# A Mamba scan that adds its chunks to the residual tensor itself, ahead of the second normalization

## The chip, the core and the metric

The kernel runs on one core of one Trainium2 chip. The metric is the device time of one execution in microseconds (us). The core's engines are TensorE (PE; its weight loads are PEld), VectorE (DVE), ScalarE (ACT), GpSimd (POOL) and SyncE (SP); an engine's DMA issues stand under its name with a q (SPq, ACTq). Each engine works through its own list of instructions in order and waits on semaphores.

## The reference

The input is `x`, 4 images of 64x64 pixels with 128 channels: B = 4 sequences of T = 4096 tokens of 128 numbers. What is computed, cut to what matters here:

```python
x = _L0_conv_ref(x, ...)                     # convolutions and attention
t = _to_tokens(x)                            # (4, 4096, 128)
t = t + _L1_attn_ref(_ln_t(t), ...)          # two Mamba scans:
#   h_f = _mamba3(x, fwd_...)
#   h_b = _mamba3(x[:, ::-1, :], bwd_...)[:, ::-1, :]
#   return h_f + h_b
t = t + _L1_ffn_ref(_ln_t(t), ...)           # spectral filters

def _ln_t(v, eps=1e-5):
    m = jnp.mean(v, axis=-1, keepdims=True)
    s = jnp.var(v, axis=-1, keepdims=True)
    return (v - m) / jnp.sqrt(s + eps)
```

## The kernel before

Every tensor between two stages lies in DRAM as 128 channels (partitions) by N = 16384 tokens, float32, 8 MB. The stages follow each other: `conv_block`, `attention` (writes the residual `t0`), `layer_norm` "ln1" (reads `t0`, writes `hn1`), `mamba` (`mamba_steps`, then `mamba_scan`), `layer_norm` "ln2", `spectral`. Each stage begins when the one before has ended on all engines. The trace leaves numbers in names out: `t` stands for `t0` and `t1`, `hn` for `hn1` and `hn2`.

**The scan.** `mamba_scan` runs the forward direction (d = 0) and the backward one (d = 1) in turns. A direction has NCH = 32 chunks of CH = 128 tokens of all 4 sequences, a 128x512 tile. A chunk goes through three parts, one after the other: *coming* (load `xin`, split into the two halves of `xc`, project, evacuate to `raw` and `acc`), *front* (convolution taps, decays `L`, weights) and *back* (output `y`, its gates, its norm, the product with `out_proj`, the result `ob`). Each engine's program is a chain of halves, `half(front, back, coming)`, and a half handles three neighbouring chunks at once: its back is of one direction, its front of the other, its coming of the first again. There are 62 halves that hold all three, and a few at either end that hold fewer. The order of work in a half is written out by hand, on each engine for itself; what one engine needs of another is a semaphore of a `Signal` (`now`: the producer has done it for this chunk; `before`: the reader of the last chunk is through).

What matters of a half, with its lines:

- VectorE: `taps` (L1465), three passes over the tiles 0 and 1 of `acc` (six instructions, of the coming chunk), then `decayed` for one half of `y` (L1501), the three taps of tile 2 (front), `add_chunk` (L1509, y += PSUM), `decayed`, `add_chunk`, the gate `zs`, the state (L1516), and the `silus` (L1479: `xs`, `bs`, `cs`). Taps and silus are `scalar_tensor_tensor` with two tensors in SBUF; the others take one tensor from PSUM.
- GpSimd: `copy_in` of the coming chunk (L1130 cast, L73 `low_part`), `decayed_state` of the back chunk (L1144, writes `stmp`), its two `gates` (L1162, y *= zs), `halo` of the front chunk (L1138, a copy of 36 columns), the `norms` (L1168, L1171) and `into_state` (L1153, twice).
- ScalarE: tanhs, exponentials `L` (L1379), `squares` (L1395, after each gate), norms (L1401), two evacuations `yt` (L1408), the raws of tiles 0 and 1 of the coming chunk (L1365, L1366), then `result` (L1414, PSUM to `ob`; L1416 stores `ob` into `h_forward` or `h_backward`), the raws of tile 2, and `b_tokens` (L1389).
- TensorE: the decay products (L1228, L1233) of the front in two pairs, the gates' product, the back's products (L1270, L1284, L1288, L1297), projections (L67), transposes (L1261, L1306) and the output (L1313).
- SyncE: in a loop over chunks, `xin` and the decay rows `rc` of each direction.

Before the loop a constant mask is loaded into `cm` and cast to `cmb`.

**The norm.** `layer_norm` takes a list of addends. It works on tiles of 4 x 512 tokens, 8 of them, double-buffered: SP loads the addends (1 MB each), VectorE adds them up (L141), TensorE takes the mean with a matrix of 1/128 (L174), VectorE centres (L145), ScalarE squares (L190), TensorE takes the variance (L178), ScalarE makes the inverse root with Ln (L197) and Exp (L200), VectorE scales (L151), ScalarE stores `y` (L202) and, for ln2, the sum (L192). ln1 has one addend; ln2 has three, `t0`, `h_forward` and `h_backward`, and its sum goes to `t1`, the residual that `spectral` reads:

```python
layer_norm(nc, sems, "ln2", [t0, hf, hb], t1, hn2, g["c_mean"])
spectral(nc, sems, g, hn2, t1, out)
```

## Time and profile before

| what | us |
|---|---|
| median of 3 runs (lowest, highest) | 5122.24 (5112.1, 5129.14) |
| the profiled execution | 5110.01 |
| its span, first to last instruction | 5107.3 |
| convolutions and attention, to 1469.66 | 1469.66 |
| ln1, 1469.66 to 1592.00 | 122.34 |
| `mamba_steps`, to the scan's loads at 1711 | 119 |
| the scan, 1711 to 3134 | 1423 |
| ln2, 3134.25 to 3276.96 | 142.71 |
| `spectral`, from 3276.96 | 1830 |

| engine, busy share | whole span | scan, 1800 to 3080 |
|---|---|---|
| PE | 86% | 96% |
| DVE | 55% | 87% |
| ACT | 46% | 73% |
| POOL | 19% | 48% |

The stage lengths are read from the first instruction of each stage in the timeline. A busy share says how full an engine is and not who sets the pace; for that the waits of one half of the scan are followed below. In the timeline a row is one instruction or a run of the same, with its start, its length, the engine, the line, output<-inputs, shapes and count; the bracket behind it is the idle time of the engine ahead of it and what ended it. Starts of neighbouring DVE rows overlap their predecessor's end a little, since the engine takes the next instruction while the last drains.

### The profile page before, as it was taken

The page shows a single profiled execution, that of the slowest core. Times are in us where ns is not written, and L with a number is a line of the kernel's source. Part 1 is how long each engine was busy: PE and PEld are TensorE (multiplying, and loading weights), DVE is VectorE, ACT ScalarE, POOL GpSimd, SP SyncE. Part 2 cuts the span into 40 slices and gives each one's busy share as a digit, 9 for nine tenths or more (in the row PEclk, how much of TensorE's full clock was granted, in tenths as well). Part 3 has the DMA queues.
Part 4 walks back from the last instruction along what each step waited for, and adds up shares of the span by engine and source line. Part 5 has one row for each costly group of instructions (what it writes and reads, how often), then busy time and mean ns, then how long its engine had stood idle before and what let it go on. Part 6 is the DMA issues. An engine that isn't in the chain of part 4 may idle for free. (4 is left out here: it accounts for less than half of the span.)

```text
span 5107.3 us, 111249 instructions
## 1 busy us (share of the span) xinstructions
PE 4393.9 (86%) x41797; PEld 3086.1 (60%) x41980; DVE 2820.4 (55%) x4166; ACT 2335.4 (46%) x5018; POOL 983.5 (19%) x902
## 2 busy tenths in 40 slices
PE   7999967888866699999999996415999999999979
PEld 6777732222225477777777774213878787878865
DVE  2111056665421588888888885422655555555634
ACT  1111013554553477777777774402545444444520
POOL 2110012102000344444444441010000000000000
PEclk9999967998986799999999997657989899888979
DMA  1000011111123100000000003777333333233368
GB/s 51 29 33 16 10 43 50 38 38 50 50 84 125 30 26 28 28 26 27 28 28 28 28 24 148 268 112 217 78 82 82 82 75 89 73 87 76 87 142 234
DMA packets 350732, 364.06 MB, mean 71 GB/s; under 512 B 162160, under 2 KB 297456, under 8 KB 336432
## 3 DMA queue, kind: packets, MB, share of 16 engines
q1 hardware_dynamic: 290896, 236.78, 17.0%
q0 software_dynamic: 12480, 55.32, 4.4%
q10 hardware_dynamic: 47040, 67.12, 3.6%
q8 instruction: 276, 4.52, 0.4%
q14 instruction: 40, 0.33, 0.0%
HBM read 214.85 MB, written 139.98 MB: 69 GB/s over the span
## 5 line engine op out<-in xcount | busy, mean ns | idle before, releaser
L2159 DVE COPY cv_gm<-cv_pf 128x512 f32<-128x512 f32 x1024 | 664.6, 686 | 418.3 <-PE cv_pf L2079 417.6
L2195 ACT ACTIVATE cv_gm<-cv_pf 128x512 f32<-128x512 f32 x1024 | 562.9, 597 | 505.6 <-PE cv_pf L2079 504.7
L2079 PE MATMUL cv_pf<-cv_ph,st_mt 64*128 64x128 f32 x8192 | 620.1, 295 | 41.9 <-issue 41.7
L2079 PEld LDWEIGHTS cv_pf<-cv_ph,st_mt 64*128 64x128 f32 x8192 | 547.0, 204 | 158.2 <-issue 91.6
L2100 PE MATMUL cv_py<-cv_gm,cv_ux 128*32 128x128 f32 x16384 | 610.8, 292 | 12.3 <-issue 10.8
L1465 DVE SCALAR_TENSOR_TENSOR mm_acc<-mm_raw,mm_cw,mm_acc 128x512 f32<-128x512 f32 x576 | 488.2, 890 | 76.3 <-ACT mm_acc L1366 71.5
L2100 PEld LDWEIGHTS cv_py<-cv_gm,cv_ux 128*32 128x32 f32 x16384 | 451.8, 116 | 65.0 <-issue 21.0
L714 ACT ACTIVATE att_e<-att_sc 128x512 f32<-128x512 f32 (+1 forms) x576 | 303.9, 559 | 331.7 <-PE att_sc L601 176.2
L794 DVE TENSOR_REDUCE att_mp<-att_pu 128x1 f32<-128x512 f32 (+2 forms) x576 | 344.5, 640 | 166.4 <-PE att_pu L688 78.6
L2040 POOL DMA_DIRECT2D y_prod<-cv_yp x64 | 56.7, 887 | 1459.8 <-DVE cv_yp L2167 1459.8
L688 PE MATMUL att_pu<-att_ks,att_qs 128*128 128x512 bf16 (+3 forms) x541 | 222.7, 422 | 69.4 <-DVE att_mp L794 57.8
L1162 POOL TENSOR_TENSOR mm_y<-mm_y,mm_zs 128x512 f32<-128x512 f32 x128 | 162.7, 1271 | 549.4 <-DVE mm_y L1509 549.3
L67 PE MATMUL conv_p<-conv_xp,conv_w 128*128 128x512 f32 x864 | 211.3, 406 | 30.0 <-DVE conv_xp L73 26.7
L601 PE MATMUL att_sc<-att_qs,att_ks 128*128 128x512 bf16 (+3 forms) x555 | 201.6, 374 | 39.8 <-ACT att_e L714 27.6
L688 PEld LDWEIGHTS att_pu<-att_ks,att_qs 128*128 128x128 bf16 x576 | 57.9, 103 | 293.8 <-DVE att_mp L794 248.8
L67 PE MATMUL conv_pa<-conv_c,conv_w 128*128 128x512 f32 x864 | 211.5, 401 | 0.0
L67 PE MATMUL conv_pb<-conv_c,conv_w 128*128 128x512 f32 x864 | 211.5, 401 | 0.0
L67 PEld LDWEIGHTS conv_p<-conv_xp,conv_w 128*128 128x128 f32 x864 | 165.8, 192 | 74.7 <-issue 26.7
L383 DVE SCALAR_TENSOR_TENSOR conv_co<-conv_pa,conv_bias,conv_sg 128x512 f32<-128x512 f32 x32 | 24.0, 751 | 322.8 <-ACT conv_sg L332 318.6
L1384 ACT ACTIVATE mm_th<-mm_acc 128x512 f32<-128x512 f32 x192 | 120.4, 627 | 159.2 <-DVE mm_acc L1465 159.2
L67 PEld LDWEIGHTS conv_pa<-conv_c,conv_w 128*128 128x128 f32 x864 | 162.7, 188 | 43.7
L67 PEld LDWEIGHTS conv_pb<-conv_c,conv_w 128*128 128x128 f32 x864 | 162.6, 188 | 43.6
(263 smaller groups left out, 7971.0 us busy)
## 6 DMA issues: line engine op xcount, KB each, us to landing
y_prod<-cv_yp POOLq DMA_DIRECT2D x64, 512.0 KB, 4.0
cv_yr<-y_prod SPq DMA_DIRECT2D x256, 128.0 KB, 3.2
ln_x<-t SPq DMA_DIRECT2D x16, 1024.0 KB, 4.8
hn<-ln_y ACTq DMA_DIRECT2D x16, 1024.0 KB, 4.6
mm_xin<-hn SPq DMA_DIRECT2D x64, 256.0 KB, 3.1
u<-dft_uo SPq DMA_DIRECT2D x16, 1024.0 KB, 4.6
cv_u<-u SPq DMA_DIRECT2D x128, 128.0 KB, 3.0
z_hat<-cv_zo SPq DMA_DIRECT2D x64, 256.0 KB, 3.6
```

The costliest lines, as they stand in the source:

```text
L67: mm = pe.matmul(out, stationary[a], moving[b], start=start and n == 0, stop=stop and n == 2, **kw)
L601: mm = pe.matmul(sc[:, i % NS, c0:], ks[:, b % 2, kt * P:(kt + 1) * P], qs[:, b % 2, G * BANK + c0:(G + 1) * BANK], start=True, stop=not diag)
L688: mm = pe.matmul(pu[:, u % 2, 0:wid], qs[:, m % 2, i * P:(i + 1) * P], ks[:, m % 2, k * BANK:k * BANK + wid], start=True, stop=not diag, s ...
L714: act.activation(e[:, i % NE, c0:], sc[:, i % NS, c0:], ACT.Exp, scale=1.0 / float(np.sqrt(P // 8))).then_inc(exped, 1)
L794: v.tensor_reduce(mp[:, i, k:k + 1], pu[:, u % 2, 0:wid], AX.X, ALU.max).then_inc(maxed, 1)
L1162: pool.tensor_tensor(t["y"][:, sl], t["y"][:, sl], t["zs"][:, sl], ALU.mult).then_inc(S["gate"].sem, 1)
L1384: act.activation(t["th"][:, k], t["acc"][:, k], ACT.Tanh).then_inc(S["th"].sem, 1)
L1465: v.scalar_tensor_tensor(t["acc"][:, k], t["raw"][:, k, :, i:i + CH], t["cw"][:, k, i:i + 1], t["acc"][:, k], ALU.mult, ALU.add).then_inc( ...
L2079: mm = pe.matmul(pf[:, n % 2, r, x * P:(x + 1) * P], mt[rows, par, half, 4 * n + x, :], ph[rows, k, par * P:(par + 1) * P], start=True, st ...
L2100: mm = pe.matmul(py[32 * q:32 * (q + 1), slot // 4, slot % 4 * P:(slot % 4 + 1) * P], ux[:, k, f, LAGS - m:2 * LAGS - m].rearrange("p j b ...
L2159: copy(gm[:, unit % 2, :, e0:e0 + 4], pf[:, n % 2, side].rearrange("p (x n) -> p n x", x=4)).then_inc(ready, 1)
L2195: evicting(act, lambda dst, src: act.activation(dst, src, ACT.Copy), 0)
```

## The change

The scan adds to the residual in place. `attention` writes `tok`, ln1 and the scan read and write it, ln2 and `spectral` read it; `t1`, `h_forward` and `h_backward` are gone. In the scan, for each chunk: SP loads the chunk's columns of `tok` into a new tile `old` (`total_in`), GpSimd adds `old` to `ob` (`add_total`), and SP stores `ob` into `tok` (`store`). ScalarE issues no store any more. SP's list is written anew, with rows and chunks loaded one half ahead. A load of `old` waits until the other direction's last store has landed. The mask constant is loaded through the tile `old` of direction 0. `layer_norm` has one addend and no sum.

```diff
@@ layer_norm
-                        if total is not None:
-                            sp.wait_ge(sum_stored[k], i * 16 + 16)
-                        for a in range(na):
-                            sp.dma_start(flat(x[:, k, a]), views[a][:, i * 2 + k, :]).then_inc(loaded[k], 16)
+                        sp.dma_start(flat(x[:, k]), src_v[:, i * 2 + k, :]).then_inc(loaded[k], 16)
...
-                    for a in range(1, na):
-                        for t in range(G):
...
-                            v.tensor_tensor(x[:, k, 0, t], x[:, k, 0, t], x[:, k, a, t], ALU.add
-                                            ).then_inc(summed, 1)
...
-                        if total is not None:
-                            act.dma_start(tot_v[:, i * 2 + k, :], flat(x[:, k, 0])).then_inc(sum_stored[k], 16)
@@ mamba_scan, sync
+                def total_in(it, d, t, S):
+
+                    S["add"].before(sp, it, 1)
+                    D[1 - d]["sig"]["stored"].before(sp, it, 16)
+                    hold(sp, passed_sp)
+                    sp.dma_start(t["old"][:], tv[:, :, chunk(it, d), :]).then_inc(S["old"].sem, 16)
+
+                def store(it, d, t, S):
+                    S["add"].now(sp, it, 1)
+                    hold(sp, passed_sp)
+                    sp.dma_start(tv[:, :, chunk(it, d), :], t["ob"][:]).then_inc(S["stored"].sem, 16)
+
+                def half(back, rows, coming):
+                    run(total_in, back)
+                    if rows:
+                        run(rows_in, rows)
+                    if coming:
+                        run(chunk_in, coming)
+                    run(store, back)
...
+                with sp.Fori(0, NCH - 2) as it:
+                    half((it, 0), (it + 1, 0), (it + 1, 1))
+                    half((it, 1), (it + 1, 1), (it + 2, 0))
@@ mamba_scan, gpsimd
+                def add_total(it, d, t, S):
+                    S["old"].now(pool, it, 16)
+                    S["ob"].now(pool, it, 1)
+                    hold(pool, passed_pool)
+                    pool.tensor_tensor(t["ob"][:], t["ob"][:], t["old"][:], ALU.add).then_inc(S["add"].sem, 1)
 
                 def half(front, back, coming):
...
                     if front:
                         run(into_state, front, 0)
                         run(into_state, front, 1)
+                    if back:
+                        run(add_total, back)
@@ mamba_scan, scalar
-                    S["ob"].now(act, it, 1)
-                    act.dma_start(ov[d][:, :, chunk(it, d), :], t["ob"][:]).then_inc(S["stored"].sem, 16)
@@ program
-    mamba(nc, sems, g, hn1, (hf, hb))
+    mamba(nc, sems, g, hn1, tok)
...
-    layer_norm(nc, sems, "ln2", [t0, hf, hb], t1, hn2, g["c_mean"])
-    spectral(nc, sems, g, hn2, t1, out)
+    layer_norm(nc, sems, "ln2", tok, hn2, g["c_mean"])
+    spectral(nc, sems, g, hn2, tok, out)
```

GpSimd's list where one half of the scan ends and the next begins, before (`xdd` closes a half; `xc` and `stmp` open the next, of the other direction's chunk):

```order
L1153 TENSOR_TENSOR mm_xdd1<-mm_xdt1,mb_dec 128x512
L1130 CAST mm_xc1<-mm_xin1 128x512
L73 TENSOR_TENSOR mm_xc1<-mm_xin1,mm_xc1 128x512
L1144 REGISTER_ALU
L1144 TENSOR_TENSOR mm_stmp1<-mm_state1,mb_etot 64x1024
L1162 TENSOR_TENSOR mm_y1<-mm_y1,mm_zs1 128x512 x2
```

The same place of the same list with the change:

```order
L1170 TENSOR_TENSOR mm_xdd1<-mm_xdt1,mb_dec 128x512
L805 REGISTER_ALU
L1194 TENSOR_TENSOR mm_ob0<-mm_ob0,mm_old0 128x512
L1147 CAST mm_xc1<-mm_xin1 128x512
L73 TENSOR_TENSOR mm_xc1<-mm_xin1,mm_xc1 128x512
```

The addition stands between the two halves, so `xc` and `stmp` of the next half now come behind an instruction that needs `ob` of this one.

SP's list, the loop of the scan, before:

```order
L1090 DMA mm_xin0<-hn1 128x4x128
L1094 REGISTER_ALU
L1094 DMA mm_rc0<-mb_rows 64x128 x2
L1090 ISA
L1090 DMA mm_xin1<-hn1 128x4x128
L1094 DMA mm_rc1<-mb_rows 64x128 x2
```

With the change, the first of the two halves in the loop:

```order
L1084 DMA mm_old0<-tokens 128x4x128
L809 ISA
L1076 ISA
L1076 DMA mm_rc0<-mb_rows 64x128 x2
L1070 ISA
L1070 DMA mm_xin1<-hn1 128x4x128
L805 REGISTER_ALU
L1089 DMA tokens<-mm_ob0 512x1x128
```

A half of SP's list now ends in a store that waits for GpSimd's addition, and the next half's loads are queued behind it.

Of the kernel before, what the change touches and what calls it, by code (L numbers as in the profile page):

```python
# [9 lines left out]
F32 = mybir.dt.float32  # L10
# [3 lines left out]
ALU = mybir.AluOpType  # L14
# [3 lines left out]
P = 128  # L18
# [57 lines left out]
def hold(eng, passed):  # L76


    eng.sem_inc(passed, 1)
# [9 lines left out]
def layer_norm(nc, sems, name, addends, total, out, c_mean):  # L89
# [4 lines left out]
    na = len(addends)  # L94
    G, ITER = 4, TILES // 8
    with s.stack:
        mean_w = s.sb("mean_w", [P, P])
        eps = s.sb("eps", [P, 1])
        x = s.sb("x", [P, 2, na, G, BANK])
# [6 lines left out]
        loaded, stored, sum_stored = ([s.sem(f"{n}{k}") for k in range(2)] for n in ("loaded", "stored", "sum_stored"))  # L106
        w_in, summed, mean_done, centred, squared, var_done, logged, rooted, normed, eps_set = (
            s.sem(n) for n in ("w_in", "summed", "mean_done", "centred", "squared", "var_done", "logged", "rooted",
                               "normed", "eps_set"))
        views = [a.rearrange("p (t n) -> p t n", n=G * BANK) for a in addends]  # L110
        out_v = out.rearrange("p (t n) -> p t n", n=G * BANK)
        tot_v = total.rearrange("p (t n) -> p t n", n=G * BANK) if total is not None else None
        flat = lambda ap: ap.rearrange("p g n -> p (g n)")
        with nc.Block() as block:

            @block.sync
            def _(sp):
                sp.dma_start(mean_w[:], c_mean).then_inc(w_in, 16)
                with sp.Fori(0, ITER) as i:
                    for k in range(2):  # L120

                        sp.wait_ge(centred, i * (2 * G) + (k + 1) * G)
                        if total is not None:
                            sp.wait_ge(sum_stored[k], i * 16 + 16)
                        for a in range(na):
                            sp.dma_start(flat(x[:, k, a]), views[a][:, i * 2 + k, :]).then_inc(loaded[k], 16)

            @block.vector
            def _(v):
                v.memset(eps[:], 1e-5).then_inc(eps_set, 1)  # L130
                v.sem_inc(normed, G)
                v.sem_inc(centred, 2 * G)

                def centre(i, k):

                    v.wait_ge(loaded[k], i * (16 * na) + 16 * na)
                    for a in range(1, na):
                        for t in range(G):
                            if a > 1:
                                v.wait_ge(summed, (i * 2 + k) * ((na - 1) * G) + (a - 2) * G + t + 1)  # L140
                            v.tensor_tensor(x[:, k, 0, t], x[:, k, 0, t], x[:, k, a, t], ALU.add  # L141
                                            ).then_inc(summed, 1)
                    for t in range(G):
                        v.wait_ge(mean_done, (i * 2 + k) * G + t + 1)
                        v.tensor_tensor(xc[:, k, t], x[:, k, 0, t], mean[:, t], ALU.subtract).then_inc(centred, 1)  # L145

                def scale(i, k):
                    v.wait_ge(stored[k], i * 16 + 16)
                    for t in range(G):
                        v.wait_ge(rooted, (i * 2 + k) * G + t + 1)  # L150
                        v.tensor_tensor(y[:, k, t], xc[:, k, t], rs[:, t], ALU.mult).then_inc(normed, 1)  # L151


                centre(0, 0)
                with v.Fori(0, ITER - 1) as i:
                    centre(i, 1)
                    scale(i, 0)
                    centre(i + 1, 0)
                    scale(i, 1)
                centre(ITER - 1, 1)  # L160
                scale(ITER - 1, 0)
                scale(ITER - 1, 1)

            @block.tensor
            def _(pe):
                pe.wait_ge(w_in, 16)
                with pe.Fori(0, ITER) as i:
                    for k in range(2):
                        pe.wait_ge(loaded[k], i * (16 * na) + 16 * na)
                        for t in range(G):  # L170
                            if na > 1:
                                pe.wait_ge(summed, (i * 2 + k) * ((na - 1) * G) + (na - 2) * G + t + 1)
                            pe.wait_ge(centred, (i * 2 + k) * G + t + 1 + G)
                            pe.matmul(mean[:, t], mean_w[:], x[:, k, 0, t], start=True, stop=True  # L174
                                      ).then_inc(mean_done, 1)
                        for t in range(G):
                            pe.wait_ge(squared, (i * 2 + k) * G + t + 1)
                            pe.matmul(var[:, t], mean_w[:], sq[:, t], start=True, stop=True).then_inc(var_done, 1)  # L178

            @block.scalar  # L180
            def _(act):
                for k in range(2):
                    act.sem_inc(stored[k], 16)
                    act.sem_inc(sum_stored[k], 16)
# [18 lines left out]
                for k in range(2):  # L203
                    act.wait_ge(stored[k], 16 * (ITER + 1))
                    if total is not None:
                        act.wait_ge(sum_stored[k], 16 * (ITER + 1))
# [636 lines left out]
def mamba(nc, sems, g, hn, outs):  # L843

    s = Scope(nc, sems, "mb")
    with s.stack:

        step = {n: s.sb(n, [P, 2, NCH, B * NH]) for n in ("dt", "nacs", "eacs", "dec", "etot")}

        step["rows"] = s.sb("rows", [4 * B * NH, T], F32R)  # L850
        mamba_steps(nc, sems, g, hn, step)
        mamba_scan(nc, sems, g, hn, step, outs)
# [145 lines left out]
def mamba_scan(nc, sems, g, hn, st, outs):  # L998
# [6 lines left out]
               st=2, sq=4, rs1=1, rs=1, yn=4, ytmm=2, yta=2, omm=1, ob=1, stored=16)  # L1005
    FROM = dict(scalar="evac thz lexp th bt sq yn yta ob stored", vector="taps zs silu w xd y yadd st",
                tensor="proj zmm lmm gmm xtmm btmm yomm ydmm stmm ytmm omm", gpsimd="xc halo xdd gate stmp rs1 rs",
                sync="xin rin")
    with s.stack:
        identb = s.sb("identb", [P, P], BF16)  # L1010
        ident = s.sb("ident", [P, P])
        cm = s.sb("cm", [P, NH * P])
# [5 lines left out]
        for d in range(2):  # L1018
# [7 lines left out]
                ("y", [P, B, DI]), ("yn", [P, B, DI]), ("yt", [P, 2, B, CH]), ("ob", [P, B, CH]),  # L1026
# [11 lines left out]
            s.sem(n) for n in ("w_in", "ready", "passed_sp", "passed_pool", "passed_pe"))  # L1038
        hv = hn.rearrange("p (b c n) -> p b c n", b=B, n=CH)
        ov = [o.rearrange("p (b c n) -> p b c n", b=B, n=CH) for o in outs]  # L1040
# [30 lines left out]
        def chunk(it, d):  # L1071
            return it if d == 0 else (NCH - 1) - it

        with nc.Block() as block:

            @block.sync  # L1076
            def _(sp):
                sp.dma_start(ident[:], g["c_ident"]).then_inc(w_in, 16)
                sp.dma_start(cm[:], g["c_causal"]).then_inc(w_in, 16)
# [6 lines left out]
                with sp.Fori(0, NCH) as it:  # L1086
                    for d, t in enumerate(D):
                        t["sig"]["xc"].before(sp, it, 2)
                        hold(sp, passed_sp)  # L1089
                        sp.dma_start(t["xin"][:], hv[:, :, chunk(it, d), :]).then_inc(t["sig"]["xin"].sem, 16)  # L1090
                        t["sig"]["lmm"].before(sp, it, 2)
                        hold(sp, passed_sp)
                        for side in range(2):
                            sp.dma_start(t["rc"][HALF * side:HALF * (side + 1)].bitcast(F32),  # L1094
                                         st["rows"][:, bass.ds(it * CH, CH)].bitcast(F32)).then_inc(t["sig"]["rin"].sem, 16)

            @block.gpsimd
            def _(pool):
                pool.wait_ge(w_in, 16 * DMAS)
                pool.tensor_copy(identb[:], ident[:]).then_inc(ready, 1)  # L1100
                pool.tensor_copy(cmb[:], cm[:]).then_inc(ready, 1)
# [70 lines left out]

                def half(front, back, coming):
# [177 lines left out]
            def _(act):  # L1351
# [58 lines left out]
                def result(it, d, t, S):  # L1410
# [4 lines left out]
                    S["ob"].now(act, it, 1)  # L1415
                    act.dma_start(ov[d][:, :, chunk(it, d), :], t["ob"][:]).then_inc(S["stored"].sem, 16)  # L1416
# [31 lines left out]
                for t in D:  # L1448
                    act.wait_ge(t["sig"]["stored"].sem, 16 * (NCH + 1))
# [874 lines left out]
def program(nc, g, out):  # L2324
# [4 lines left out]
    c3, t0, t1, hn1, hn2, hf, hb = (scratch(n) for n in ("c3", "t0", "t1", "hn1", "hn2", "h_forward", "h_backward"))  # L2329
    sems = []  # L2330
    conv_block(nc, sems, g, c3)
    attention(nc, sems, g, c3, t0)
    layer_norm(nc, sems, "ln1", [t0], None, hn1, g["c_mean"])
# [56 lines left out]
```

## Rows read from the trace of the kernel before

**Rows 1.** The instructions on the tile `ob`: durations in ns, first and last start.

```profile
L1414 ACT ACTIVATE mm_ob<-mm_D x64: 597/597/599, 1762.5 to 3129.5; 128x512 f32<-128x512 f32 x64
...
DMA to landing us min/median/max: 2.6/2.6/3.9
```

**Rows 2.** Timeline of ScalarE in one half of the scan.

```profile
2390.57 0.60 ACT L1414 ACTIVATE mm_ob<-mm_D 128x512 f32<-128x512 f32 x1
...
2392.08 0.60 ACT L1365 ACTIVATE mm_raw<-mm_C 128x512 f32<-128x512 f32 x1 [0.92 <-ACT mm_ob L1414]
...
2394.20 0.63 ACT L1384 ACTIVATE mm_th<-mm_acc 128x512 f32<-128x512 f32 x1 [0.57 <-DVE mm_acc L1465]
...
2399.71 0.42 ACT L1395 ACTIVATE mm_yn<-mm_y 128x256 f32<-128x256 f32 x1 [0.35 <-POOL mm_y L1162]
...
2400.52 1.12 ACT L1379 ACTIVATE mm_L<-mm_A,mb_nacs 128x128 f32<-128x128 f32 x4
...
2403.91 0.37 ACT L1379 ACTIVATE mm_L<-mm_B,mb_nacs 128x128 f32<-128x128 f32 x1 [0.46 <-PE mm_A L1233]
```

**Rows 3.** Timeline of TensorE's weight loads, same half.

```profile
2402.58 0.10 PEld L1228 LDWEIGHTS mm_A<-mm_cmb,mm_identb 128*128 128x128 bf16 x1
2406.13 0.42 PEld L1261 LDWEIGHTS mm_A<-mm_ident,mm_xs 128*128 128x128 f32 x4 [0.57 <-ACT mm_L L1379]
```

**Rows 4.** Timeline of GpSimd, same half.

```profile
2387.14 0.61 POOL L1130 CAST mm_xc<-mm_xin 128x512 fp32r<-128x512 f32 x1
2387.83 1.29 POOL L73 TENSOR_TENSOR mm_xc<-mm_xin,mm_xc 128x512 fp32r<-128x512 f32 x1
2389.07 1.90 POOL L1144 TENSOR_TENSOR mm_stmp<-mm_state,mb_etot 64x1024 f32<-64x1024 f32 x1
2398.34 1.27 POOL L1162 TENSOR_TENSOR mm_y<-mm_y,mm_zs 128x512 f32<-128x512 f32 x1 [7.38 <-DVE mm_y L1509]
```

**Rows 5.** Timeline of VectorE, same half.

```profile
2389.41 5.42 DVE L1465 SCALAR_TENSOR_TENSOR mm_acc<-mm_raw,mm_cw,mm_acc 128x512 f32<-128x512 f32 x6 [0.59 <-ACT mm_acc L1366]
2395.35 2.31 DVE L1465 SCALAR_TENSOR_TENSOR mm_acc<-mm_raw,mm_cw,mm_acc 128x512 f32<-128x512 f32 x3
2397.58 0.68 DVE L1509 TENSOR_TENSOR mm_y<-mm_y,mm_C 128x512 f32<-128x512 f32 x1
...
2399.98 0.69 DVE L1509 TENSOR_TENSOR mm_y<-mm_y,mm_D 128x512 f32<-128x512 f32 x1 [1.12 <-PE mm_D L1288]
```

**Rows 6.** VectorE's first tap of that half alone, and all 576 taps.

```profile
2389.41 2.10 DVE L1465 SCALAR_TENSOR_TENSOR mm_acc<-mm_raw,mm_cw,mm_acc 128x512 f32<-128x512 f32 x1 [0.59 <-ACT mm_acc L1366]
L1465 DVE SCALAR_TENSOR_TENSOR mm_acc<-mm_raw,mm_cw,mm_acc x576: 731/741/2430, 1720.6 to 3089.3; 128x512 f32<-128x512 f32 x192
```

**Rows 7.** GpSimd's small copy: all 64, the longest, and VectorE beside it.

```profile
L1138 POOL COPY mm_raw<-mm_raw x64: 209/216/1766, 1727.7 to 3095.1; 128x36 f32<-128x36 f32 x64
1752.22 1.77 POOL L1138 COPY mm_raw<-mm_raw 128x36 f32<-128x36 f32 x1
1752.63 1.28 DVE L1479 SCALAR_TENSOR_TENSOR mm_xs<-mm_th,mm_acc 128x512 f32<-128x512 f32 x2
```

**Rows 8.** Landing of `xin`; windows row: busy of PE, PEld, DVE, ACT, POOL; clock, DMA.

```profile
DMA to landing us min/median/max: 2.9/3.1/3.4
1800.00:3080.00 1280.00, 1227.53 (x7984) 937.70 (x8101) 1116.17 (x1596) 939.25 (x2540) 620.62 (x592) 1.00 0.09 27
```

**Rows 9.** The norms' first issue and last store; ln2's wait (total, times, longest).

```profile
1469.66 0.33 SPq L118 DMA_DIRECT2D ln_mean_w<-in_c_mean  x1
1586.71 0.34 ACTq L202 DMA_DIRECT2D hn<-ln_y  x1
3134.25 0.34 SPq L118 DMA_DIRECT2D ln_mean_w<-in_c_mean  x1
3272.56 0.34 ACTq L202 DMA_DIRECT2D hn<-ln_y  x1
DVE ln_x L141 <- DMA ln_x<-h_backward: 32.7, 7, 10.9
```

More of the change, by code:

```diff
@@ L86, in release, with layer_norm @@
     sems.clear()
-def layer_norm(nc, sems, name, addends, total, out, c_mean):
+def layer_norm(nc, sems, name, src, out, c_mean):
     s = Scope(nc, sems, name)
-    na = len(addends)
     G, ITER = 4, TILES // 8
@@ L105, in layer_norm @@
         var = s.ps("var", [P, G, BANK])
-        loaded, stored, sum_stored = ([s.sem(f"{n}{k}") for k in range(2)] for n in ("loaded", "stored", "sum_stored"))
-        w_in, summed, mean_done, centred, squared, var_done, logged, rooted, normed, eps_set = (
-            s.sem(n) for n in ("w_in", "summed", "mean_done", "centred", "squared", "var_done", "logged", "rooted",
+        loaded, stored = ([s.sem(f"{n}{k}") for k in range(2)] for n in ("loaded", "stored"))
+        w_in, mean_done, centred, squared, var_done, logged, rooted, normed, eps_set = (
+            s.sem(n) for n in ("w_in", "mean_done", "centred", "squared", "var_done", "logged", "rooted",
                                "normed", "eps_set"))
-        views = [a.rearrange("p (t n) -> p t n", n=G * BANK) for a in addends]
-        out_v = out.rearrange("p (t n) -> p t n", n=G * BANK)
-        tot_v = total.rearrange("p (t n) -> p t n", n=G * BANK) if total is not None else None
+        src_v, out_v = (a.rearrange("p (t n) -> p t n", n=G * BANK) for a in (src, out))
         flat = lambda ap: ap.rearrange("p g n -> p (g n)")
@@ L168, in _ @@
                     for k in range(2):
-                        pe.wait_ge(loaded[k], i * (16 * na) + 16 * na)
+                        pe.wait_ge(loaded[k], i * 16 + 16)
                         for t in range(G):
-                            if na > 1:
-                                pe.wait_ge(summed, (i * 2 + k) * ((na - 1) * G) + (na - 2) * G + t + 1)
                             pe.wait_ge(centred, (i * 2 + k) * G + t + 1 + G)
-                            pe.matmul(mean[:, t], mean_w[:], x[:, k, 0, t], start=True, stop=True
+                            pe.matmul(mean[:, t], mean_w[:], x[:, k, t], start=True, stop=True
                                       ).then_inc(mean_done, 1)
@@ L1004, in mamba_scan @@
                gmm=1, w=4, xtmm=2, btmm=1, bt=1, xd=2, xdd=2, yomm=2, ydmm=2, y=2, yadd=2, gate=2, stmm=2, stmp=1,
[L1005 to L1008, printed above, removed]
+               st=2, sq=4, rs1=1, rs=1, yn=4, ytmm=2, yta=2, omm=1, ob=1, old=16, add=1, stored=16)
+    FROM = dict(scalar="evac thz lexp th bt sq yn yta ob", vector="taps zs silu w xd y yadd st",
+                tensor="proj zmm lmm gmm xtmm btmm yomm ydmm stmm ytmm omm", gpsimd="xc halo xdd gate stmp rs1 rs add",
+                sync="xin rin old stored")
     with s.stack:
@@ L1025, in mamba_scan @@
                 ("bt", [P, B, DS]), ("state", [DS, B, DI]), ("stmp", [DS, B, DI]), ("zs", [P, B, DI]),
-                ("y", [P, B, DI]), ("yn", [P, B, DI]), ("yt", [P, 2, B, CH]), ("ob", [P, B, CH]),
+                ("y", [P, B, DI]), ("yn", [P, B, DI]), ("yt", [P, 2, B, CH]), ("ob", [P, B, CH]), ("old", [P, B, CH]),
                 ("ssq", [P, B]), ("rs", [P, B]))}
@@ L1038, in mamba_scan @@
             s.sem(n) for n in ("w_in", "ready", "passed_sp", "passed_pool", "passed_pe"))
+        cm = D[0]["old"][:].rearrange("p b n -> p (b n)")
         hv = hn.rearrange("p (b c n) -> p b c n", b=B, n=CH)
-        ov = [o.rearrange("p (b c n) -> p b c n", b=B, n=CH) for o in outs]
+        tv = total.rearrange("p (b c n) -> p b c n", b=B, n=CH)
         DMAS = 3 + 2 * 6
@@ L1085, in _, with chunk_in @@
                 credits(sp, "sync")
[L1086 to L1095, printed above, removed]
+                def chunk_in(it, d, t, S):
+                    S["xc"].before(sp, it, 2)
+                    hold(sp, passed_sp)
+                    sp.dma_start(t["xin"][:], hv[:, :, chunk(it, d), :]).then_inc(S["xin"].sem, 16)
@@ new lines, in rows_in @@
+                def rows_in(it, d, t, S):
+                    S["lmm"].before(sp, it, 2)
+                    hold(sp, passed_sp)
+                    for side in range(2):
+                        sp.dma_start(t["rc"][HALF * side:HALF * (side + 1)].bitcast(F32),
+                                     st["rows"][:, bass.ds(it * CH, CH)].bitcast(F32)).then_inc(S["rin"].sem, 16)
+                def total_in(it, d, t, S):
+                    S["add"].before(sp, it, 1)
+                    D[1 - d]["sig"]["stored"].before(sp, it, 16)
+                    hold(sp, passed_sp)
+                    sp.dma_start(t["old"][:], tv[:, :, chunk(it, d), :]).then_inc(S["old"].sem, 16)
@@ new lines, in _ @@
+                run(chunk_in, (0, 0))
+                run(rows_in, (0, 0))
+                run(chunk_in, (0, 1))
+                run(rows_in, (0, 1))
+                run(chunk_in, (1, 0))
+                with sp.Fori(0, NCH - 2) as it:
+                    half((it, 0), (it + 1, 0), (it + 1, 1))
+                    half((it, 1), (it + 1, 1), (it + 2, 0))
+                half((NCH - 2, 0), (NCH - 1, 0), (NCH - 1, 1))
+                half((NCH - 2, 1), (NCH - 1, 1), None)
+                half((NCH - 1, 0), None, None)
@@ L1097, in _ @@
+                half((NCH - 1, 1), None, None)
+                for t in D:
+                    sp.wait_ge(t["sig"]["stored"].sem, 16 * (NCH + 1))
             @block.gpsimd
@@ L2327, in scratch @@
         return nc.dram_tensor(name, (P, N), F32, kind="Internal").ap()
-    c3, t0, t1, hn1, hn2, hf, hb = (scratch(n) for n in ("c3", "t0", "t1", "hn1", "hn2", "h_forward", "h_backward"))
+    c3, tok, hn1, hn2 = (scratch(n) for n in ("c3", "tokens", "hn1", "hn2"))
     sems = []
     conv_block(nc, sems, g, c3)
-    attention(nc, sems, g, c3, t0)
-    layer_norm(nc, sems, "ln1", [t0], None, hn1, g["c_mean"])
+    attention(nc, sems, g, c3, tok)
+    layer_norm(nc, sems, "ln1", tok, hn1, g["c_mean"])
     release(nc, sems)
-    mamba(nc, sems, g, hn1, (hf, hb))
+    mamba(nc, sems, g, hn1, tok)
     release(nc, sems)
-    layer_norm(nc, sems, "ln2", [t0, hf, hb], t1, hn2, g["c_mean"])
-    spectral(nc, sems, g, hn2, t1, out)
+    layer_norm(nc, sems, "ln2", tok, hn2, g["c_mean"])
+    spectral(nc, sems, g, hn2, tok, out)
 def laid_out(inputs):
```

25 lines of the change are left out of this document (9 added, 16 removed).

## The prediction

> **What bounds the kernel now.** The change touches two stages, so I read the timeline of each and not the shares. The scan makes 64 results in turns, the first evacuated at 1762.5, the last at 3129.5 [rows 1]: 1367 us over 63, 21.7 a half. The windows row of the scan has TensorE busy for 1227.5 us of 1280, the clock at 1.00 (2.4 GHz) and DMA at 0.09 [rows 8]. Which instructions close the ring shows in the waits. TensorE's transpose of `xs` waits 0.57 us for ScalarE's last exponentials [rows 3]; ScalarE's third batch of exponentials waits 0.46 us for TensorE's second decay product [rows 2]; and that product starts at 2402.58 [rows 3] and needs the exponentials that run from 2400.52 for 1.12 us, to 2401.64 [rows 2]. So there are 0.94 us of slack between those two, and ahead of the exponentials stand the `squares`, which wait 0.35 us for GpSimd's gate at 2399.71 [rows 2]. **GpSimd's first gate is 0.94 us from the ring.** It starts at 2398.34, after an idle time of 7.38 us [rows 4]. VectorE is not on the ring there: after its third group of taps it waits 1.12 us for TensorE [rows 5].
>
> ln2 takes 138.31 us from its first issue (3134.25) to its last store (3272.56), ln1, with one addend, 117.05 (1469.66 to 1586.71) [rows 9]. ln2's VectorE waits 32.7 us for the third addend to land [rows 9].
>
> **The norm.** With the change ln2 runs ln1's instructions: 64 additions, 16 loads and 8 stores of 1 MB fewer. ln1 is the price: 138.31 - 117.05 = **21.3 us less**. Both begin with TensorE idle and the rest of the pipeline is the same, so I allow 19 to 23.
>
> **ScalarE.** The 64 stores go. `raw` of tile 2 waits 0.92 us behind `ob` and the issue [rows 2]; without it ScalarE is at its next tanh 0.9 us sooner, where it already waits 0.57 us for VectorE's taps [rows 2]. Nothing: the wait grows. If taps come sooner too, the exponentials behind them still stand ahead of a gate that sets the time.
>
> **SP.** The list is longer by one load and one store a half, and a store now blocks what is behind it until the addition is done, about 2.5 to 4 us after `ob`. Behind it are `old`, which in every second half also waits for the landing of the other direction's store (2.6 to 3.1 us, the nearest landings [rows 1, 8]), the rows and `xin` of the half after. Added up: addition done at 2393.4, store landed by 2397, `old` landed by 2401, rows and `xin` by 2403. `old` is needed at 2412.8, the others at 2412 and later. 10 us of cover, and DMA is 9% busy [rows 8]: nothing. If that cover went, GpSimd's whole list would be late by what is missing. The last half has a tail: before, `ob` ends at 3130.09 and its store lands 2.6 us behind an issue [rows 1]; now the addition (1.27) and SP's turn (some 0.2) come between: **1.5 us more**, once.
>
> **GpSimd.** The addition has the shape and types of a gate, 1.27 us [rows 4]. As work it is free: GpSimd is idle for 7.38 us ahead of the gate. But it moves three others. Before, the cast of `xc` (0.61), its low part (1.29) and `stmp` (1.90) run from 2387.14, right behind `xdd` [rows 4]. Now they stand behind the addition, which waits for `ob`: 2390.57 + 0.60, so 2391.25. The four, 5.07 us, would end at 2396.3, 2.0 us ahead of the gate, if nothing held them up.
>
> Something does. VectorE's six taps of that half take 5.42 us [rows 5], and the first alone takes 2.10 where the median of all 576 is 741 ns [rows 6]. It starts at 2389.41, while GpSimd's `stmp` multiplies until 2390.97 [rows 4]. So a tap (two tensors in SBUF) stands still while GpSimd multiplies tensors in SBUF: 1.36 us. The reverse shows too: GpSimd's 36-column copy, 216 ns by the median, took 1.77 us where `xs`, two such VectorE instructions back to back, started 0.41 us behind it, and it ended as they did [rows 7]. In the old order all but `stmp` ran beside VectorE instructions that read PSUM; in the new one the four come to stand at 2391.25, in the middle of the taps. The taps gain 1.36 us (nobody holds the first one): they are spaced 0.66, so the fourth starts at 2391.40 and the sixth ends at 2393.5. What follows depends on the order in which the two engines are let in, which no row of steady state shows. Three walks, all from these durations:
>
> - *Two between*, as [rows 7] has it (GpSimd waits for the running instruction and one more): addition 2392.05 to 2393.3, taps 5 and 6 to 2394.55, cast to 2395.15 beside `decayed`, taps 7 and 8 to 2396.6, low part to 2397.9, tap 9 to 2398.5, `stmp` to 2400.4. Gate at 2400.45, 2.1 us late; less the slack of 0.94, **1.2 us a half**.
> - *Whole runs* (GpSimd waits until the taps have passed): addition from 2393.5 to 2394.75, taps 7 to 9 to 2397.05, then cast, low part and `stmp`, 3.80 us, to 2400.85. Gate at 2400.9, 2.55 late: **1.6**.
> - *One between*: addition 2391.4 to 2392.65, a tap, cast to 2393.9, a tap, low part to 2395.85, a tap, `stmp` 2396.5 to 2398.4, then three taps (2.31 [rows 5]) to 2400.6, `add_chunk` (0.68), gate at 2401.3: 2.95 late, **2.0**.
>
> In each the second gate is late by less, `ob` moves with the ring, and so the next half begins the same way. I take the middle one, 1.6. Times 62 halves, **99 us more**. The bounds of this price are 0 (all four fit in, 2.0 us of slack) and 136 (2.2).
>
> The Trainium skill weighs in on the same point (SBUF — State Buffer, section "SBUF: two separate sides"): VectorE with two SBUF inputs and GpSimd reading SBUF take one pair of ports as an exclusive lock, whichever starts first has it for the whole instruction. The whole-length block of [rows 6] agrees. Taken at its word it would let the waiting engine in at each end, the third walk; the copy of [rows 7] let two pass, which speaks against that.
>
> **Sum.** 5110.0 (the profiled execution) + 99 - 21.3 + 1.5 = 5189. The profiled run is the fastest of four; the median of the runs is 12 us above it, the middle of all four (5110, 5112, 5122, 5129) 7 us. I put the time half way between the two readings, at 5189 + 6 = **5195**.
>
> **Rivals.**
>
> - *It all fits in (the other side).* If GpSimd and VectorE share the stretch with a delay of under 2.0 us for GpSimd's four and under 2.5 (1.36 given back, 1.12 of wait) for VectorE, the gate keeps its place, and the change gives ln2's time: 5117 - 20 = 5097. It decides at the gate's start: as long as it starts within 2399.3, there is no loss. For: the 2.0 us, and GpSimd was last held up in one copy of 64. Against: nine taps and four GpSimd instructions in five microseconds, and each of the four reads SBUF. 0.15.
> - *Half a block.* Only some of the four meet a tap, and a half costs 0.1 to 0.5 us: 5117 - 20 + 62 x 0.3 = 5116. 0.10.
> - *One between.* 5117 + 124 - 20 = 5221. 0.20. This is also where the skill's page points.
> - *The loads are late.* `old` lands behind `ob` because SP's list hangs on the store. 10 us of cover speak against it. Each us that is missing costs about one per half, 62 us; with 2 us, 5117 + 99 + 124 - 20 = 5320. 0.03.
> - *The norm gives nothing back* (ln2 stays at 138 us since something else of it, TensorE's clock, sets its pace): 5195 + 21 = 5216. ln1 speaks against it. 0.02.
>
> **How the numbers follow.** The forecast has 0.50 (1.2 to 1.8 a half, 5165 to 5215). Low end 5105: it leaves out most of the first rival. High end 5255: 2.2 a half, and the slowest of the runs. A measurement of this kernel tells about 0.3%, 15 us, from no change. Faster by more than that: 0.15, the first rival. Within: 0.10, the second. Slower: 0.75, all others.
>
> **What would show it.** `ob` every 23.3 us in the steady part where it is 21.7; VectorE's taps with several of 1.3 to 2.7 us a half and none at the first; GpSimd's four instructions behind `ob` with lengths over 0.61, 1.29, 1.90, or gaps; no idle time of GpSimd ahead of the first gate, and ScalarE's `squares` waiting 2 us and more for it; ln2 with 117 us from first issue to last store; DMA never the releaser of the addition. The forecast is wrong if the half stays at 21.7 us, and its reason is wrong if the half grows while the gate starts on time, or if the addition waits for `old`.

## The result and the profile after

The changed kernel takes 5171.26 us (median of 4 runs, 5158.87 to 5184.53) beside 5117.17 us for the kernel before (4 runs, 5106.71 to 5129.14): a ratio of 1.0105, 95% interval 1.0068 to 1.0142. Measured once more beside the experiments it was 1.013 (1.010 to 1.0161). It is slower by 1.0 to 1.3%.

The profiled execution's span went from 5107.3 to 5157.0 us. By stages, with the first issue or the last result of each as its mark:

| | before | after | difference |
|---|---|---|---|
| first `ob` | 1762.5 | 1763.4 | +0.9 |
| 63 halves to the last `ob` | 1367.0 | 1459.9 | +92.9 |
| last `ob` to ln2's first issue | 4.75 | 6.27 | +1.5 |
| ln2, first issue to last store | 138.31 | 116.13 | -22.2 |
| last store to the spectral stage's first issue | 4.40 | 4.34 | -0.1 |
| spectral stage, to the end | 1830.3 | 1807.0 | -23.3 |

The first five rows add up to +73 us, and the second to the fourth of them are the change's. The first `ob` came anywhere from 1760.7 to 1772.2 us in the ten profiles of this study. The last row is not the change's. The ten profiles put the spectral stage anywhere from 1807 to 1844 us, the changed kernel's own two at 1807 and 1844, the kernel before's two at 1830 and 1824. The granted clock of that stage goes with it: 0.86 of full speed in the profiles of 1807 and 1813 us, 0.84 in those of 1830 to 1844. Why it differs between executions no run shows.

**The pace.** The tile `ob` in the changed kernel (durations in ns, first and last start):

```profile
L1439 ACT ACTIVATE mm_ob<-mm_D x64: 597/597/601, 1763.4 to 3223.3; 128x512 f32<-128x512 f32 x64
L1194 POOL TENSOR_TENSOR mm_ob<-mm_ob,mm_old x64: 1262/1715/1791, 1764.2 to 3224.0; 128x512 f32<-128x512 f32 x64
```

1459.9 us over 63 is 23.17 a half, beside 21.70 [rows 1]. The question is where the ring runs now, the chain of waits that closes once a half and so sets its length. The addition needs 1.26 us when nothing is in its way and has 1.72 by the median.

**GpSimd** in one half of the changed kernel, timeline:

```profile
2413.04 1.71 POOL L1194 TENSOR_TENSOR mm_ob<-mm_ob,mm_old 128x512 f32<-128x512 f32 x1 [4.21 <-ACT mm_ob L1439]
2414.70 1.07 POOL L1147 CAST mm_xc<-mm_xin 128x512 fp32r<-128x512 f32 x1
2415.85 1.59 POOL L73 TENSOR_TENSOR mm_xc<-mm_xin,mm_xc 128x512 fp32r<-128x512 f32 x1
2417.41 2.35 POOL L1161 TENSOR_TENSOR mm_stmp<-mm_state,mb_etot 64x1024 f32<-64x1024 f32 x1
2422.55 2.68 POOL L1179 TENSOR_TENSOR mm_y<-mm_y,mm_zs 128x512 f32<-128x512 f32 x2 [2.80 <-DVE mm_y L1530]
```

GpSimd waits 4.21 us for `ob`, with nothing behind it allowed to start. The three that used to fill that time [rows 4] stand behind it. The four take 6.72 us where their own durations add up to 5.07: the other 1.65 us I put down to waits for VectorE's taps, which is tested below. And still GpSimd is idle for 2.80 us ahead of the gate: it isn't GpSimd's own list that makes the gate late, it is VectorE, whose `add_chunk` the gate waits for.

**VectorE**, same half, timeline; the second row's five taps, then the third row's three:

```profile
2411.04 0.75 DVE L1486 SCALAR_TENSOR_TENSOR mm_acc<-mm_raw,mm_cw,mm_acc 128x512 f32<-128x512 f32 x1 [0.60 <-ACT mm_acc L1391]
2412.20 5.80 DVE L1486 SCALAR_TENSOR_TENSOR mm_acc<-mm_raw,mm_cw,mm_acc 128x512 f32<-128x512 f32 x5 [0.41 <-ACT mm_acc L1391]
...
2418.52 3.36 DVE L1486 SCALAR_TENSOR_TENSOR mm_acc<-mm_raw,mm_cw,mm_acc 128x512 f32<-128x512 f32 x3
2421.80 0.68 DVE L1530 TENSOR_TENSOR mm_y<-mm_y,mm_C 128x512 f32<-128x512 f32 x1
...
2423.18 0.69 DVE L1530 TENSOR_TENSOR mm_y<-mm_y,mm_D 128x512 f32<-128x512 f32 x1
```

The first tap is free now (0.75, it was 2.10 [rows 6]), and the other eight take 9.16 us where eight free ones take about 5.7 (five at a spacing of 0.66 and a length of 0.74 make 3.4, and three take 2.31 [rows 5]). The wait of 1.12 us for TensorE that stood ahead of the second `add_chunk` [rows 5] is gone.

**ScalarE**, same half:

```profile
2423.93 0.42 ACT L1420 ACTIVATE mm_yn<-mm_y 128x256 f32<-128x256 f32 x1 [0.35 <-POOL mm_y L1179]
...
2424.75 1.12 ACT L1404 ACTIVATE mm_L<-mm_A,mb_nacs 128x128 f32<-128x128 f32 x4
...
2427.04 1.14 ACT L1404 ACTIVATE mm_L<-mm_B,mb_nacs 128x128 f32<-128x128 f32 x4
```

The third batch of exponentials waited 0.46 us for TensorE [rows 2]; now nothing stands ahead of it but ScalarE's own work, which starts from the gate. TensorE waits in its place. Its load for the second decay product, which [rows 3] had without a wait, is the second row here; the first is a load of the state's product, a little earlier:

```profile
2423.13 0.62 PEld L1322 LDWEIGHTS mm_A<-mm_xdd,mm_bt 128*64 128x64 f32 x4 [1.00 <-DVE mm_y L1522]
...
2425.92 0.10 PEld L1253 LDWEIGHTS mm_A<-mm_cmb,mm_identb 128*128 128x128 bf16 x1 [0.50 <-ACT mm_L L1404]
```

The ring has come to run over VectorE's taps and GpSimd's gate. The gate is the last of several ways, and not by much. TensorE also waits for VectorE itself, 1.00 us in the first of these rows and 0.77 us for VectorE's `zs` behind it, and neither wait is there in the kernel before. ScalarE's `squares` wait only 0.35 us for GpSimd's gate, since the exponentials ahead of them wait for VectorE's taps too, by way of a tanh (3.25 us). So what is shown is that VectorE is late; how much of the loss would stay if the gate alone were on time, no run separates. GpSimd's waits from 1800 to 3080 (total, times, longest):

```profile
POOL mm_y L1179 <- DVE mm_y L1530: 154.0, 55, 2.8
POOL mm_ob L1194 <- ACT mm_ob L1439: 117.9, 28, 4.2
POOL mm_ob L1194 <- issue: 111.7, 27, 4.1
```

The loads of `old` land 2.7 to 3.5 us behind their issue, and no DMA is named as what releases the addition. ln2 answers to [rows 9]:

```profile
3229.57 0.35 SPq L115 DMA_DIRECT2D ln_mean_w<-in_c_mean  x1
3345.70 0.34 ACTq L184 DMA_DIRECT2D hn<-ln_y  x1
```

### The profile page after: what moved, and what is told of

Read it like the earlier page. It is cut to its first block and busy times, and to the rows that moved or that the text cites. A ratio compares the mean times of both kernels' runs of the same rounds, so it can differ in the third digit from the quotient of the medians.

```text
span 5157.0 us, 111579 instructions
## 1 busy us (share of the span) xinstructions
PE 4383.9 (85%) x41797; PEld 3065.2 (59%) x41980; DVE 2910.7 (56%) x4102; ACT 2322.0 (45%) x5018; POOL 1235.9 (24%) x966
## 5 line engine op out<-in xcount | busy, mean ns | idle before, releaser
L1486 DVE SCALAR_TENSOR_TENSOR mm_acc<-mm_raw,mm_cw,mm_acc 128x512 f32<-128x512 f32 x576 | 623.2, 1118 | 101.3 <-ACT mm_acc L1391 96.4
L2100 PE MATMUL cv_pf<-cv_ph,st_mt 64*128 64x128 f32 x8192 | 608.5, 291 | 41.5 <-issue 41.4
L2100 PEld LDWEIGHTS cv_pf<-cv_ph,st_mt 64*128 64x128 f32 x8192 | 535.8, 200 | 156.8 <-issue 87.9
L2121 PEld LDWEIGHTS cv_py<-cv_gm,cv_ux 128*32 128x32 f32 x16384 | 447.9, 115 | 64.6 <-issue 22.2
```

Source lines behind the costliest of these rows:

```text
L1486: v.scalar_tensor_tensor(t["acc"][:, k], t["raw"][:, k, :, i:i + CH], t["cw"][:, k, i:i + 1], t["acc"][:, k], ALU.mult, ALU.add).then_inc( ...
L2100: mm = pe.matmul(pf[:, n % 2, r, x * P:(x + 1) * P], mt[rows, par, half, 4 * n + x, :], ph[rows, k, par * P:(par + 1) * P], start=True, st ...
L2121: mm = pe.matmul(py[32 * q:32 * (q + 1), slot // 4, slot % 4 * P:(slot % 4 + 1) * P], ux[:, k, f, LAGS - m:2 * LAGS - m].rearrange("p j b ...
```

## The experiments

The theory: the pace follows the start of GpSimd's first gate, and the gate is late since the addition, and what it pushes behind `ob`, meets VectorE's taps at SBUF. The rivals: the queue alone (GpSimd's list is moved behind `ob`, and the ports don't matter), and the added work itself (1.27 us, wherever it stands). Every kernel is run beside the kernel before, and only the first two experiments compute the whole result.

**The addition at another place.** GpSimd's list gets a fourth argument, the back chunk of the half before, and SP stores one half later:

```diff
-                def half(front, back, coming):
+                def half(front, back, coming, last):
...
                     if back:
                         run(norms, back)
+                    if last:
+                        run(add_total, last)
                     if front:
                         run(into_state, front, 0)
                         run(into_state, front, 1)
-                    if back:
-                        run(add_total, back)
```

> The change, but GpSimd adds a chunk's total one half later, behind the norms of the next half, where VectorE reads PSUM only and GpSimd idled 1.3 us. Port theory (the loss is that the addition and the three instructions behind it meet VectorE's taps): copies and stmp go back to where they were, the half back to 21.7 us (ob to ob), the first tap blocked again (2.1 us), ln2 116 us, total some 21 us under the kernel before (ratio 0.996). Rival, the added work itself (1.27 us of GpSimd a half, wherever it stands): a half of 22.9 us or more, ratio over 1.01.

Measured: ratio 0.9946 (0.9916 to 0.9976), half 21.64 us (63 of them), ln2 117.2. GpSimd's timeline has the addition in the old gap between the norms and `xdd`, and `xc` and `stmp` again right behind `xdd`, ahead of the taps:

```profile
2415.32 1.59 POOL L1199 TENSOR_TENSOR mm_ob<-mm_ob,mm_old 128x512 f32<-128x512 f32 x1
2416.88 2.05 POOL L1175 TENSOR_TENSOR mm_xdd<-mm_xdt,mb_dec 128x512 f32<-128x512 f32 x2
```

The added work costs nothing. That rival falls. This version computes the whole and is faster than both kernels.

**Only the addition among the taps.** As above, but `add_total` of the last half stands behind `decayed_state`:

```diff
                     if back:
                         run(decayed_state, back)
+                    if last:
+                        run(add_total, last)
                     if back:
                         run(gates, back)
```

> The change, but the addition stands behind the next half's copies and stmp instead of ahead of them: it still waits for ob and still falls among the taps, but nothing of GpSimd is queued behind it that the gate needs. Port theory: one tap more is blocked (about 1.1 us), against 1.12 us of VectorE's wait: gate 1.1 us late, 0.94 of it slack, a half of 21.7 to 22.0 us. Rival, the queue alone (GpSimd's list moved behind ob, ports of no matter): 21.7 us. If both say nearly the same, what tells them apart is a second tap of 1.7 us or more in each half.

Measured: ratio 0.9925 (0.9891 to 0.996), 21.78 us over the 63 halves, 21.66 in the steady part. The six taps take 6.45 us where they took 5.42, so a second one is held (the first lasts 2.1 us, the second 1.8, as was expected if the ports matter):

```profile
2302.39 6.45 DVE L1501 SCALAR_TENSOR_TENSOR mm_acc<-mm_raw,mm_cw,mm_acc 128x512 f32<-128x512 f32 x6 [0.59 <-ACT mm_acc L1406]
2312.35 1.27 POOL L1184 TENSOR_TENSOR mm_y<-mm_y,mm_zs 128x512 f32<-128x512 f32 x1 [6.71 <-DVE mm_y L1545]
```

The gate is 1.03 us later against the taps, and the steady half doesn't change: this is the slack, from its safe side.

**The wait without the work.**

```diff
-                    pool.tensor_tensor(t["ob"][:], t["ob"][:], t["old"][:], ALU.add).then_inc(S["add"].sem, 1)
+                    pool.tensor_tensor(t["ob"][:, :, 0:1], t["ob"][:, :, 0:1], t["old"][:, :, 0:1], ALU.add
+                                       ).then_inc(S["add"].sem, 1)
```

> The change, but the addition covers one column of 128 in each sequence (the rest of the residual's update is left out): the wait for ob and the place stay, 1.2 us of work go. Port theory: the cast, low part and stmp still fall among the taps, a half of 22.4 to 22.6 us. Rival, the queue alone: 3.8 us of work from 0.1 us behind ob end 4.9 us before the gate is due, a half of 21.7 us. Rival, the added work itself: 21.7 us too.

Measured: ratio 0.9988 (0.9951 to 1.0026), half 22.08 us, 22.14 steady. It missed both: it lies between what was expected of the ports (22.4 to 22.6) and of the two rivals (21.7). The taps speak for the ports: five take 4.77 us, where five free ones take 3.4, and three 3.36, where they took 2.31, with nothing of the addition's size beside them. The expectation had the gate 0.3 to 0.5 us too late, by the same walk as in the prediction.

**The work without the wait.**

```diff
-                    S["ob"].now(pool, it, 1)
                     hold(pool, passed_pool)
-                    pool.tensor_tensor(t["ob"][:], t["ob"][:], t["old"][:], ALU.add).then_inc(S["add"].sem, 1)
+                    pool.tensor_tensor(t["old"][:], t["old"][:], t["old"][:], ALU.add).then_inc(S["add"].sem, 1)
...
                     S["add"].now(sp, it, 1)
+                    S["ob"].now(sp, it, 1)
```

> The change, with GpSimd's addition at the same place in its list and of the same size, but of two copies of the loaded total into the load's tile, so that it doesn't wait for ob (the sum with the scan's result is left out; SP's store waits for ob itself). The work without the wait. Port theory: addition and cast pass before the taps begin, the low part and stmp each meet one tap; VectorE loses 1.3 us more than before, of which 1.1 are slack: a half of 21.8 to 22.1 us. Rival, the queue alone: 21.7 us. Rival, the added work itself: 22.9 us or more.

Measured: ratio 0.9963 (0.9937 to 0.9989), half 21.71 us, which is what the queue's rival said and below the 21.8 to 22.1 of the ports. The six taps take 6.20 us, 0.78 more than before, and it costs nothing; the expectation had 1.3 us. The work is also a little less than in the change: the sum of a tile with itself takes 1.04 us, not 1.26. By its pace alone this run doesn't tell ports from queue; what the taps lose tells only that they are held.

**The same time without SBUF reads.** This is the run that decides between ports and queue.

```diff
-                    pool.tensor_tensor(t["ob"][:], t["ob"][:], t["old"][:], ALU.add).then_inc(S["add"].sem, 1)
+                    pool.memset(t["old"][:].rearrange("p b n -> p (b n)").bitcast(mybir.dt.uint8)[:, 0:1472], 0).then_inc(S["add"].sem, 1)
```

> The change, with the addition replaced by a fill of about the same length (1472 bytes of each partition of the loaded total's tile; 1.3 us by the fill of 1572 numbers) that waits for the same ob and reads nothing (the residual's update is left out). Wait, place and time on GpSimd stay, the SBUF reads go. Port theory: taps run beside the fill, the rest of GpSimd's list still meets them: VectorE loses one tap's block of 1.0 us less, a half of 22.5 to 22.8 us. Rival, the queue with the added time (GpSimd late because of its own work): 23.2 us as in the change.

Measured: ratio 1.0007 (0.9981 to 1.0034), half 21.98 us, 22.02 steady. That is below both expectations, the ports' (22.5 to 22.8) and the queue's (23.2). The timelines of GpSimd and VectorE:

```profile
2402.35 1.32 POOL L1194 MEMSET mm_old<- 128x1472 uint8 x1 [4.11 <-issue]
2403.62 1.20 POOL L1147 CAST mm_xc<-mm_xin 128x512 fp32r<-128x512 f32 x1
```

```profile
2401.61 3.75 DVE L1486 SCALAR_TENSOR_TENSOR mm_acc<-mm_raw,mm_cw,mm_acc 128x512 f32<-128x512 f32 x5 [0.40 <-ACT mm_acc L1391]
2405.89 4.25 DVE L1486 SCALAR_TENSOR_TENSOR mm_acc<-mm_raw,mm_cw,mm_acc 128x512 f32<-128x512 f32 x3
```

The fill holds GpSimd for 1.32 us, longer than the addition's own 1.26, and waits for the same `ob`; it isn't stretched, and the taps beside it aren't either: five take 3.75 us, beside 5.80, and of the 0.37 us that they still have over free ones (3.38) the last tap has all, which meets the cast. The three taps behind them take 4.25 us, more than the change's 3.36, since GpSimd's list reaches them earlier. All eight take 8.00 us beside 9.16, and the half is 1.2 us shorter than the change's. The queue alone would have kept 23.2, and GpSimd is again idle ahead of the gate, for 2.01 us. So without the addition's reads 1.16 of the change's 1.52 us a half are gone; the 0.36 that stay come from the three instructions that it pushes among the taps. The fill also writes less than the addition does, 1472 bytes of a partition and not 2048, which no run tells apart from the reads.

**The norm alone.** The kernel before, with ln2 and the spectral stage on the attention's residual (the scan's outputs are left out of the sum):

```diff
-    layer_norm(nc, sems, "ln2", [t0, hf, hb], t1, hn2, g["c_mean"])
-    spectral(nc, sems, g, hn2, t1, out)
+    layer_norm(nc, sems, "ln2", [t0], None, hn2, g["c_mean"])
+    spectral(nc, sems, g, hn2, t0, out)
```

> The kernel before, but ln2 and the spectral stage read the attention's residual alone (the scan's two outputs are written and not added): the norm's part of the change by itself. ln2 from first issue to last store 116 to 117 us where it was 138, the scan's half 21.7 us, total 21 us under before (ratio 0.996). If the spectral stage, which was 23 us shorter in the changed kernel's profile, is shorter because of the norm, it is shorter here too and the ratio is 0.992; if because of the scan or by chance, it is not.

Measured: ratio 0.9935 (0.9903 to 0.9968), half 21.70 us, ln2 114.74 us, the spectral stage 1837.4. ln2 is 21 to 24 us shorter than in the two profiles of the kernel before (135.5 and 138.31), and the spectral stage isn't shorter.

**The two kernels once more**, for the stage that isn't touched.

> The changed kernel itself once more, beside e5, e6 and the kernel before on one chip. All theories: a half of 23.2 us, ln2 116 us. The stages alone (scan 93 us longer, its end 1.5, ln2 22 shorter) give a ratio of 1.014; the first measurement gave 1.0105, with the spectral stage 23 us shorter in the profile. If that stage is shorter by chance, its length here (1807 us before) comes out anywhere from 1805 to 1840; if the change causes it, it stays under 1815.

Measured: ratio 1.013 (1.010 to 1.0161), half 23.17 us, ln2 116.2, spectral stage 1844.2.

> The kernel before once more, for its stages: a half of 21.70 us, ln2 138 us, and one more sample of the spectral stage (1830 us in the first profile). If that stage varies by chance between executions it may come out anywhere from 1805 to 1840 us here; if the change causes the shorter one, it is 1825 us or more.

Measured (one run): half 21.70 us, ln2 135.5 where 138 was expected, spectral stage 1824.2. The changed kernel gave 1807.0 and 1844.2: not the change's doing. In this second pair of profiles the norm gives 19.3 us, and all that isn't the spectral stage grows by 76 us, beside 73 in the first.

**All of them together.** For each profile I take one steady half: its length, and the time from the start of its first tap to the start of its first gate (before: 2346.08 to 2355.01; change: 2341.53 to 2353.04; the others at the same place of their timelines).

| kernel | tap to gate | later than before | less 1.06 | steady half | longer than before |
|---|---|---|---|---|---|
| before | 8.93 | | | 21.66 | |
| the addition behind the norms | 8.97 | 0.04 | 0 | 21.67 | 0.01 |
| work without wait | 9.71 | 0.78 | 0 | 21.67 | 0.01 |
| behind `stmp` | 9.96 | 1.03 | 0 | 21.66 | 0 |
| no reads | 10.36 | 1.43 | 0.37 | 22.02 | 0.36 |
| wait without work | 10.48 | 1.55 | 0.49 | 22.14 | 0.48 |
| the change | 11.51 | 2.58 | 1.52 | 23.18 | 1.52 |

In each profile all steady halves between 1900 and 3000 us have the same time from tap to gate within 0.05 us. One number, a slack of 1.06 us, fits them all: the three kernels that lose time give 1.06 or 1.07, and the one that is 1.03 us late loses nothing. The table can't tell the gate from VectorE, since in each of these kernels the gate starts as soon as VectorE's `add_chunk` is done.

## Why the prediction was right

- *The direction and the sum* were right, and so was the stretch where the time is lost: the taps, held by the addition and what stands behind it. In numbers: 5110 + 99 - 21.3 + 1.5 was 79 us more; the stages that the change touches grew by 73. By the runs it is 54 us the first time (interval 35 to 73) and 66 the second (51 to 82). The predicted time, 5195, is 24 above the first median, and 14 above the 5181 of the second.
- *The ring.* The gate was said to be 0.94 us from it; the kernels above give 1.06. ScalarE's own wait ahead of its exponentials and TensorE's load both turned as the ring said.
- *The block of the taps by GpSimd's reads.* Shown by the fill that reads nothing.
- *The order of admission* was wrong, and that the time came out so near is luck. The chosen middle, 1.6 us a half, was near the measured 1.52, but not for its reason: it let all taps pass ahead of the addition and then made GpSimd's own four instructions the last to end, 2.55 us late. In the runs the engines take turns one for one, and the gate waits for VectorE: the taps behind the first two last 0.75, 1.78, 1.09, 1.76 us, and then 1.78 beside `stmp`. That is the third walk, which the rival "one between" priced at 2.0. Its gate was 2.95 us late, the real one 2.58. Two things were off by little. A held tap ends some 0.55 us behind the end of GpSimd's row (2415.31 behind 2414.75 for the first), where the walk gave it 0.64, four times; and the slack is 1.06. The copy in [rows 7] had let two instructions pass, and I read an order from it that the taps don't follow. Why two pass there and one here no run settles: in the change the copy lasts 1.77 us by the median of 64, and lets two pass in 63 of them.
- *Two of its signs did not show.* GpSimd was to have no idle time ahead of the first gate, and has 2.80 us; ScalarE's `squares` were to wait 2 us and more for it, and wait 0.35, since the tanh and the exponentials ahead of them come late too. Both follow from the same step: the middle walk had GpSimd late and forgot what else hangs on VectorE. The other signs came: `ob` every 23.2 us, three taps of 1.76 to 1.78 us and none at the first, GpSimd's four all longer, ln2 at 116.1 us, no DMA ahead of the addition.
- *The taps' start* was put too early: the second tap waits 0.41 us for ScalarE, which the block of the first had hidden.
- *The norm* gave 22.2 us by the first pair of profiles and 19.3 by the second, 21.3 said. *The tail*: 1.5, as said.
- *ScalarE and SP* cost and gave nothing: `raw` of tile 2 follows `ob` at once, the wait ahead of the tanhs grew from 0.57 to 2.1 us, and `old` never holds the addition.
- *The rival on the other side*, that it all fits in, was wrong as a forecast, and its threshold (gate by 2399.3, 0.96 us late) was nearly right: behind `stmp` the addition makes the gate 1.03 late and costs nothing.
- The Trainium skill's rule (SBUF — State Buffer, section "SBUF: two separate sides") has the port pair as an exclusive lock for the whole instruction, between a two-input VectorE instruction and a GpSimd one that reads SBUF. The whole-length blocks agree, and so does the limit to reads: the 1.32 us fill held nobody. It says that whichever starts first has the pair. I read turns from that, and the taps had them; the copy that two pass doesn't fit this reading.

## What to carry to other kernels

An instruction added to an engine that is half idle costs what it pushes behind its wait, not its own length: look at what stood in the gap before, and at which instructions of the other engine it will now meet. Where GpSimd and VectorE both read SBUF, the place of an instruction in the half decides, and the same 1.27 us cost 1.5 us in one place and nothing in another; put it beside VectorE's PSUM work, or where there is slack (behind the norms it took 1.59 us, its first part beside `cs`, which reads two tensors in SBUF, and cost nothing). Before the price of a delay is added up, measure how far the delayed instruction is from the ring, here 1.06 us.

## What was not expected of the hardware

A GpSimd fill of 1472 bytes of a partition runs beside VectorE's taps with no effect on either (the taps beside it 0.74 us each, the fill 1.325 to 1.327 in all 64), where an addition of about the same length adds about 1 us to a tap. And a copy of 36 columns, 0.2 us of work, takes 1.77 us by the median of the changed kernel's 64, and ends as VectorE's `xs` pair does. It starts some 0.40 us ahead of that pair there, where it started 0.59 us ahead in the kernel before and passed in 0.2 us, all but once. So by these rows it is held by instructions that start after it, while the pair isn't held by more than some 0.02 us. No run shows why.
